# Layer 3 of a DLRM tower with activations as the stationary operand, results as columns

## Chip, cores and metric

One core of a Trainium2 chip runs the kernel. The metric is the device time of one launch in microseconds, the median of the runs. Lower is better.

## What is computed

A batch of 512 samples has one dense vector and 26 looked-up embedding vectors each. The pairwise dot products of the 27 vectors and the dense vector pass through three layers. The changed part is the last line.

```python
e = jnp.stack([tbl_0[ids[:, 0]], ..., tbl_25[ids[:, 25]]], axis=1)
T = jnp.concatenate([r_dense[:, None, :], e], axis=1)          # 512 x 27 x 128
Z = jnp.einsum('bnd,bmd->bnm', T, T)
z = Z[:, iu0, iu1]                                             # 351 pairs
h = jnp.concatenate([z, r_dense], axis=1)                      # 512 x 479
h = jnp.maximum(h @ W_top1 + b_top1, 0.0)                      # 512 x 512
h = jnp.maximum(h @ W_top2 + b_top2, 0.0)                      # 512 x 256
y = h @ W_top3                                                 # 512 x 1
```

Everything is fp32. W_top3 has 256 rows and one column.

## The kernel before

The batch is cut into 4 tiles of 128 samples (`TILES`, `LAST` = 3). The order of work on each engine is written out by hand, and the engines wait for each other through semaphores. In the first half, up to about 52 us, TensorE looks up 12 of the tables by one-hot matmuls (`look`, lines 369 and 377) while GpSimd gathers the rows of the others by indirect DMA. After it, each tile goes through the transposes (`turn`), the dot products (`gram_half`, line 400), the folding and moving of pairs by VectorE, ScalarE and GpSimd, and the layers.

All layers hold activations transposed: features on partitions, samples along the free dimension. Layer 1 writes 4 chunks of 128 features into PSUM, ScalarE's relu brings them to `h1` in SBUF. Layer 2 (line 444, for the last tile line 472) gives 2 chunks of 128 features; relu with the bias (lines 640 and 692) puts them into `h2`, 128 partitions x 2 chunks x 128 samples. Layer 3 contracts over the 256 features in two accumulating matmuls. `w3_sb` holds the weight column as 128 partitions x 2 chunks; a slice `w3_sb[:, k:k + 1]`, 128x1, is the stationary operand and `h2[:, k, :]`, 128x128, the moving one, so each tile's result is one row of 128 samples on partition 0.

Layer 3 of tiles 0 to 2 (`layer3`, line 452) goes into one PSUM bank, `y_ps`. Tile 2's call stands inside `layers_last`, between the second and the third chunk of the last tile's layer 1 (line 463). The last tile's own call (line 477) writes to `y_last_ps`, in the bank of the dot products. It waits for each chunk's relu separately (line 476).

VectorE copies the first three tiles' results (line 775) and then the last tile's (line 777) from PSUM to `y_sb`, a row of 512 elements on one partition; each copy adds 1 to `s_y`. SyncE has issued all its loads by then, the last at line 311. It waits until `s_y` is 2, writes the row with one transfer of 2 KB (line 313), and waits for that transfer (line 314). The barrier that closes the program comes next; its instructions carry line 159 in the profile. `y_sb` lies in the space of `table_sb[0]`, and the weights' tiles are named `w_sb` in the profile, b2's is `b_sb`.

Of the kernel before, what the change touches and what calls it, by code (L numbers as in the profile page):

```python
# [12 lines left out]
TILE = 128  # L13
TILES = BATCH // TILE
LAST = TILES - 1
# [7 lines left out]
CHUNKS1, CHUNKS2 = HIDDEN1 // 128, HIDDEN2 // 128  # L23
# [100 lines left out]
def low_pieces(g, c=CHUNKS):  # L124

    return CHUNKS // PIECE * g + -(-c // PIECE)
# [27 lines left out]
def build(nc, dense, ids, lookup_ids, row_ids, tables, stacked, w1, w2, b2, w3, choose, y):  # L154
# [4 lines left out]
    with ExitStack() as ctx:  # L159
        def sb(name, shape, dt=fp32):  # L160
            return ctx.enter_context(nc.sbuf_tensor(name, shape, dt))

        def ps(name, shape):
            return ctx.enter_context(nc.psum_tensor(name, shape, fp32))

        def sem(name):
            return ctx.enter_context(nc.semaphore(name))
# [5 lines left out]
        table_sb = [sb(f"table_sb{i}", [LOADED_PARTS, 2, CHUNKS, DIM]) for i in range(TABLE_RING)]  # L173
# [12 lines left out]
        w3_sb = sb("w3_sb", [128, CHUNKS2])  # L186
# [2 lines left out]
        assert FOLDED * GROUPS <= CHUNKS1 * DIM and TILE == DIM  # L189
        h1 = [table_sb[0][:, i, 0:CHUNKS1, :] for i in range(2)]  # L190
        h2 = table_sb[0][:, 0, CHUNKS1:CHUNKS1 + CHUNKS2, :]
        y_sb = table_sb[0][0:1, 1, CHUNKS1:2 * CHUNKS1, :].rearrange("p c d -> p (c d)")
        folded = [table_sb[1][:, i, 0:CHUNKS1, :].rearrange("p c d -> p (c d)")[:, 0:FOLDED * GROUPS]
                  .rearrange("p (c g) -> p c g", g=GROUPS) for i in range(2)]

# [1 line left out]
        gram = ps("gram", [128, 2, HALF, 32])  # L197
# [5 lines left out]
        y_ps = kept_ps[2]  # L203
        h2_ps = kept_ps[3]
        layer1_last_ps = [turned[0][:, 0, :], turned[1][:, 0, :], h1_ps[1][:, 0:TILE], h1_ps[0][:, 0:TILE]]
        y_last_ps = gram[:, 1].rearrange("p g c -> p (g c)")[0:1, 0:TILE]
        layer2_last_ps = [gram[:, 0].rearrange("p g c -> p (g c)")[:, 0:TILE], h2_ps[:, 0:TILE]]

        s_ids = sem("s_ids")
# [6 lines left out]
        s_out = sem("s_out")  # L216
# [26 lines left out]
        s_y = sem("s_y")  # L243
# [3 lines left out]
        def broadcast_ids(g):  # L247
            members = LOOK_GROUPS[g]
            a, n = members[0], len(members)
            slot, at = place(a)  # L250
            return ids_sb[slot][:, at:at + n, :], lookup_ids[a:a + n, :].partition_broadcast(LOADED_PARTS)
# [16 lines left out]
        @block.sync  # L268
        def _(sp):
            def load_ids(g):  # L270
                if g >= PLACES:

                    sp.wait_ge(s_onehot, CHUNKS * (g - 1))
                to, source = broadcast_ids(g)
                sp.dma_start(to, source).then_inc(s_lookup_ids[g], 16)

            def load_tables(g):
                if g >= TABLE_RING:

                    sp.wait_ge(s_low, low_pieces(g - 3))  # L280
                for i in LOOK_GROUPS[g]:
                    r = i * min(ROWS)
                    sp.dma_start(table_sb[(i // 2) % TABLE_RING][:, i % 2],
                                 stacked[r:r + LOADED_PARTS * CHUNKS, :].rearrange("(p c) d -> p c d", c=CHUNKS))\
                      .then_inc(s_table[g], 16)

            def load_first_tables(h):
                a, b = FIRST_LOADS[h]
                for i in LOOK_GROUPS[0]:
                    r = i * min(ROWS)  # L290
                    sp.dma_start(table_sb[0][:, i, a:b],
                                 stacked[r:r + LOADED_PARTS * CHUNKS, :].rearrange("(p c) d -> p c d", c=CHUNKS)[:, a:b])\
                      .then_inc(s_first_tables[h], 16)

            sp.dma_start(ids_all[:], ids).then_inc(s_ids, 16)
            load_first_tables(0)
            load_first_tables(1)
            load_ids(1)
            load_tables(1)
            sp.dma_start(dense_rows[:], dense.rearrange("(j p) d -> p j d", p=TILE)).then_inc(s_dense, 16)  # L300
            for g in range(2, NGROUPS):
                load_tables(g)
                load_ids(g)
            sp.dma_start(choose_sb[:], choose).then_inc(s_mask, 16)
            for k in range(K1):
                sp.wait_ge(s_onehot_read, W1_FROM + W1_SPACING * k)
                sp.dma_start(w1_sb[:, k, :], w1[:, k, :]).then_inc(s_w1, 16)
            sp.wait_ge(s_onehot_read, W2_FROM)
            sp.dma_start(w2_sb[:], w2.rearrange("(k p) n -> p k n", p=128)).then_inc(s_w2, 16)
            sp.dma_start(b2_sb[:], b2).then_inc(s_b2, 16)  # L310
            sp.dma_start(w3_sb[:], w3).then_inc(s_w3, 16)
            sp.wait_ge(s_y, 2)
            sp.dma_start(y.rearrange("b o -> o b"), y_sb[:]).then_inc(s_out, 16)
            sp.wait_ge(s_out, 16)

        @block.gpsimd
        def _(pool):
# [17 lines left out]
        def _(pe):  # L335
# [68 lines left out]
            def layer1_out(t, c):  # L404
                return layer1_last_ps[c] if t == LAST else h1_ps[t % 2][:, c * TILE:c * TILE + TILE]
# [43 lines left out]
            def layer3(t):  # L449
                pe.wait_ge(s_h2, t + 1)  # L450
                for k in range(CHUNKS2):
                    last = pe.matmul(y_ps[0:1, t * TILE:t * TILE + TILE], w3_sb[:, k:k + 1], h2[:, k, :],  # L452
                                     start=(k == 0), stop=(k == CHUNKS2 - 1))
                last.then_inc(s_y_ps, 1)

            def layers_last():
                t = LAST
                pe.wait_ge(s_pairs_act, t + 2)
                pe.wait_ge(s_pairs_dve, t + 2)
                pe.wait_ge(s_pairs_pool, 2)  # L460
                for c in range(CHUNKS1):
                    for k in range(SLABS):
                        last = pe.matmul(layer1_out(t, c), w1_sb[:, k, c * 128:c * 128 + 128], pairs[t % 2][:, k, :],  # L463
                                         start=False, stop=(k == SLABS - 1))
                    last.then_inc(s_h1_ps, 1)
                    if c == 1:
                        layer3(t - 1)
                for c in range(CHUNKS2):
                    for k in range(CHUNKS1):
                        if c == 0:  # L470
                            pe.wait_ge(s_h1, t + (k + 1))
                        last = pe.matmul(layer2_last_ps[c], w2_sb[:, k, c * 128:c * 128 + 128], h1[t % 2][:, k, :],  # L472
                                         start=(k == 0), stop=(k == CHUNKS1 - 1))
                    last.then_inc(s_h2_ps, 1)
                for k in range(CHUNKS2):
                    pe.wait_ge(s_h2, t + (k + 1))
                    last = pe.matmul(y_last_ps, w3_sb[:, k:k + 1], h2[:, k, :], start=(k == 0), stop=(k == CHUNKS2 - 1))
                last.then_inc(s_y_ps, 1)

            pe.wait_ge(s_identity, 2)  # L480
# [22 lines left out]
            g = NGROUPS - 1  # L503
# [23 lines left out]
            gram_half(2, 0)  # L527
            layer1_pairs(1, 0, 2)
            layer3(0)
            layer1_dense(2)  # L530
            gram_half(2, 1)
# [4 lines left out]
            turn(3, 2)  # L536
            layer1_pairs(2, 0, 2)
            layer3(1)
            turn(3, 3)
            gram_half(LAST, 0)  # L540
# [3 lines left out]
            layer1_dense_last(3, 4)  # L544
            layer2(2, 0, 2)
            layers_last()

        def set_columns(t, k):
# [146 lines left out]
        def _(dve):  # L695
# [76 lines left out]
                fold(LAST, h)  # L772
                move_half(LAST, h)
            dve.wait_ge(s_y_ps, LAST)
            dve.tensor_copy(y_sb[:, 0:LAST * TILE], y_ps[0:1, 0:LAST * TILE]).then_inc(s_y, 1)
            dve.wait_ge(s_y_ps, TILES)
            dve.tensor_copy(y_sb[:, LAST * TILE:], y_last_ps).then_inc(s_y, 1)


# [51 lines left out]
```

## Time and profile before

| | us |
|---|---|
| median of 3 runs | 103.19 |
| lowest and highest of them | 102.17, 103.87 |
| the profiled execution | 103.76 |
| its span, first to last instruction | 102.0 |
| PE busy | 95.1 |
| DVE busy | 66.3 |
| ACT busy | 57.1 |
| POOL busy | 60.5 |

The profile is of one execution. PE is TensorE's matmuls, PEld its weight loads, DVE is VectorE, ACT ScalarE, POOL GpSimd and SP SyncE. An engine's name with a q behind it is its sequencer, for DMA issues and semaphores among others. A row names the line of the kernel, the operation, output<-input by the program's names with shapes (partitions x elements; of a matmul, rows*columns of the stationary operand and then the moving one), and the times. The span leaves out what lies around the first and the last instruction, which is why the execution's own time is longer.

### The profile page before, as it was taken

Reading aid. Unit: us, or ns where it says so; the run is one execution under the profiler, and the core shown is the slowest. Engines: PE = TensorE matmul, PEld = TensorE weight load, DVE = VectorE, ACT = ScalarE, POOL = GpSimd, SP = SyncE. Lnnn points to the kernel's source line nnn. Section 1 sums busy time; section 2 is a strip of 40 time slices with the busy share of each in tenths; the row PEclk is TensorE's granted clock in tenths of the full one; section 3 lists DMA queues with packets and bytes.
Section 4 is the critical chain, followed back from the end, with each engine's and each line's share of the span. In section 5 each row is a group of like instructions: output and inputs, shape, how many; then the busy total and the mean of one; then the engine's idle time right before and its main releaser. Section 6 shows DMA issues by size and latency. Waiting matters only on the chain.

```text
span 102.0 us, 3466 instructions
## 1 busy us (share of the span) xinstructions
PE 95.1 (93%) x1516; PEld 81.7 (80%) x1516; DVE 66.3 (65%) x139; ACT 57.1 (56%) x96; POOL 60.5 (59%) x74
## 2 busy tenths in 40 slices
PE   3999999999999999999999899999997997988991
PEld 4996778888888888888898789889887985977880
DVE  2069999999999999999981903073304952737201
ACT  3225077999998993991902397149400880336230
POOL 2067777778777777777777777777777500314000
PEclk9999999999999999999999999999999999999999
DMA  2899999969949948964522222222222200000000
GB/s 74 240 376 411 366 382 328 391 148 278 394 95 275 394 97 280 289 192 156 146 58 58 51 55 58 58 51 58 51 58 66 51 18 0 6 6 0 6 0 1
DMA packets 7091, 15.35 MB, mean 151 GB/s; under 512 B 2051, under 2 KB 3331, under 8 KB 7076
## 3 DMA queue, kind: packets, MB, share of 16 engines
q1 hardware_dynamic: 4946, 10.80, 30.4%
q0 software_dynamic: 1856, 3.80, 14.6%
q10 hardware_dynamic: 274, 0.53, 1.5%
q8 instruction: 12, 0.20, 0.7%
q14 instruction: 3, 0.02, 0.1%
HBM read 15.12 MB, written 0.00 MB: 148 GB/s over the span
## 4 chain that ended last, share of the span: by engine, by line
PE 86%; DVE 7%; issue 4%; ACT 1%; POOL 1%; POOLq 0%; DVEq 0%; ACTq 0%
PE kept_ps L377 21%; PE kept_ps L369 21%; PE gram L400 12%; PE kept_ps L431 7%; PE turned L482 6%; PE turned L351 5%; DVE pairs L554 3%; PE kept_ps L413 3%; PE kept_ps L444 2%; PE kept_ps L452 2%; PE turned L463 2%; PE kept_ps L463 2%; DVE vectors L742 1%; PE kept_ps L472 1%; PE gram L472 1%
## 5 line engine op out<-in xcount | busy, mean ns | idle before, releaser
L330 POOL DMA_INDIRECT rows<-table,ids_all x58 | 57.7, 994 | 21.6 <-issue 17.1
L705 DVE TENSOR_SCALAR onehot<-ids_sb,row_ids_sb 125x1024 fp32r<-125x1024 int32 (+1 forms) x48 | 33.5, 738 | 3.7 <-DMA ids_sb<-lookup_ids 3.7
L369 PE MATMUL kept_ps<-onehot,high 125*128 125x512 f32 (+1 forms) x96 | 29.7, 391 | 0.1
L377 PE MATMUL kept_ps<-onehot,low 125*128 125x512 f32 (+1 forms) x96 | 29.3, 387 | 0.0
L377 PEld LDWEIGHTS kept_ps<-onehot,low 125*128 125x128 f32 x96 | 17.6, 188 | 4.2 <-DVE low L713 1.3
L369 PEld LDWEIGHTS kept_ps<-onehot,high 125*128 125x128 f32 x96 | 17.2, 188 | 2.8
L600 ACT COPY vectors<-kept_ps 128x512 f32<-128x512 f32 (+3 forms) x16 | 12.7, 904 | 7.5 <-PE kept_ps L377 7.5
L713 DVE TENSOR_TENSOR low<-table_sb,high 125x512 fp32r<-125x512 f32 x24 | 16.3, 680 | 0.6 <-ACT high L591 0.6
L723 DVE COPY table_sb<-gram 128x192 f32<-128x192 f32 x8 | 2.9, 356 | 19.6 <-PE gram L400 19.6
L611 ACT COPY vectors<-turned 128x512 f32<-128x512 f32 (+1 forms) x13 | 13.4, 1064 | 3.6 <-PE turned L351 3.6
L400 PE MATMUL gram<-vectors 128*32 128x27 f32 x1024 | 13.1, 195 | 2.1 <-issue 1.6
L400 PEld LDWEIGHTS gram<-vectors 128*32 128x32 f32 x1024 | 11.0, 109 | 4.6 <-issue 3.4
L554 ACT COPY pairs<-table_sb 32x96 f32<-32x96 f32 (+3 forms) x34 | 8.7, 257 | 6.9 <-DVE table_sb L728 6.6
L586 ACT CAST high<-table_sb 125x2048 fp32r<-125x2048 f32 x5 | 9.8, 1951 | 2.7 <-DMA table_sb<-stacked 2.7
L431 PE MATMUL kept_ps<-pairs,w_sb 128*128 128x128 f32 x72 | 9.4, 281 | 0.0
L351 PE MATMUL turned<-identity,rows 128*128 128x128 f32 x58 | 8.8, 275 | 0.2 <-DVE vectors L742 0.2
L554 DVE COPY pairs<-table_sb 32x96 f32<-32x96 f32 (+3 forms) x36 | 8.5, 237 | 0.7
L431 PEld LDWEIGHTS kept_ps<-pairs,w_sb 128*128 128x128 f32 x72 | 8.5, 192 | 0.1
L554 POOL COPY pairs<-table_sb 32x48 f32<-32x48 f32 (+1 forms) x10 | 2.2, 218 | 10.7 <-DVE table_sb L728 10.4
L351 PEld LDWEIGHTS turned<-identity,rows 128*128 128x128 f32 x58 | 7.0, 141 | 1.7 <-issue 0.6
L633 ACT ACTIVATE table_sb<-kept_ps 128x512 f32<-128x512 f32 x3 | 1.8, 598 | 10.4 <-PE kept_ps L431 10.3
L482 PE MATMUL turned<-identity 128*128 128x128 f32 x30 | 6.1, 393 | 1.5 <-POOL identity L320 1.5
(48 smaller groups left out, 65.7 us busy)
## 6 DMA issues: line engine op xcount, KB each, us to landing
table_sb<-stacked SPq DMA_DIRECT2D x10, 512.0 KB, 7.2
ids_sb<-lookup_ids SPq DMA_DIRECT2D x5, 512.0 KB, 4.6
w_sb<-w SPq DMA_DIRECT2D x4, 256.0 KB, 4.3
rows<-table,ids_all POOLq DMA_INDIRECT x58, 4.3
table_sb<-stacked SPq DMA_DIRECT2D x2, 384.0 KB, 5.6
ids_sb<-lookup_ids ACTq DMA_DIRECT2D x1, 512.0 KB, 4.5
w_sb<-w SPq DMA_DIRECT2D x1, 512.0 KB, 4.1
table_sb<-stacked SPq DMA_DIRECT2D x2, 128.0 KB, 4.6
```

The costliest lines, as they stand in the source:

```text
L330: pool.indirect_dma_start(rows[:, t % ROW_TILES, g, :], None, tables[tile_tables(t)[g]], bass.IndirectOffsetOnAxis(ids_all[:, first_id + g ...
L351: last = pe.transpose(turned[n % 2][:, i, :], rows[:, t % ROW_TILES, g, :], identity[:])
L369: pe.matmul(bank(i)[:, first:], high[slot][:, at, c, :], onehot[:, n % ONEHOT_RING, j, first:], start=(c == 0), stop=False)
L377: last = pe.matmul(bank(i)[:, first:], low[slot][:, at, c, :], onehot[:, n % ONEHOT_RING, j, first:], start=False, stop=(c == CHUNKS - 1))
L400: last = pe.matmul(gram[q * QUAD:q * QUAD + QUAD, h, g, 0:VECTORS], v, v[:, 0:VECTORS], start=True, stop=True)
L431: last = pe.matmul(layer1_out(t, c), w1_sb[:, k, c * 128:c * 128 + 128], pairs[t % 2][:, k, :], start=False, stop=ends_bank)
L482: pe.transpose(turned[1][:, j % SET, :], identity[:], identity[:])
L554: return copy(pairs[t % 2][s * QUAD:s * QUAD + slab_rows(s), :, q * GROUPS + a:q * GROUPS + b], folded[t % 2][q * QUAD:q * QUAD + slab_row ...
L600: act.copy(vectors[:, a:b, column], bank(i)[:, a:b]).then_inc(s_kept_act, 1)
L611: act.copy(set_columns(t, k), turned[n % 2][:, 0:len(tile_set(t, k)), :]).then_inc(s_vec, 1)
L705: dve.tensor_scalar(onehot[:, chunk % ONEHOT_RING, 0:n, first:], ids_sb[slot][0:TABLE_PARTS, at:at + n, first:], row_ids_sb[:, c:c + 1], N ...
L713: dve.tensor_tensor(low_place(g)[:, :, c:e], table_place(g)[:, :, c:e], high_place(g)[:, :, c:e].bitcast(fp32), ALU.subtract).then_inc(s_l ...
```

## The change

In layer 3 the operands change places: `h2[:, k, :]`, 128x128, is stationary and `w3_sb[:, k:k + 1]`, 128x1, moves. A tile's result is then a column, one sample on each of 128 partitions. `y_ps` uses 3 columns, `y_last_ps` one, and `y_sb` is 128 partitions x 4. The copies take 128x3 and 128x1 elements. SyncE writes the columns of the first three tiles after the first copy and the last column after the second one, each element of 4 bytes apart, and waits for both. The output tensor is the same.

```diff
-        y_sb = table_sb[0][0:1, 1, CHUNKS1:2 * CHUNKS1, :].rearrange("p c d -> p (c d)")
+        y_sb = table_sb[0][:, 1, CHUNKS1, 0:TILES]
...
-        y_last_ps = gram[:, 1].rearrange("p g c -> p (g c)")[0:1, 0:TILE]
+        y_last_ps = gram[:, 1].rearrange("p g c -> p (g c)")[:, 0:1]
...
+            y_columns = y.rearrange("(t p) o -> p (t o)", p=TILE)
+            sp.wait_ge(s_y, 1)
+            sp.dma_start(y_columns[:, 0:LAST], y_sb[:, 0:LAST], allow_slow_non_contiguous=True).then_inc(s_out, 16)
             sp.wait_ge(s_y, 2)
-            sp.dma_start(y.rearrange("b o -> o b"), y_sb[:]).then_inc(s_out, 16)
-            sp.wait_ge(s_out, 16)
+            sp.dma_start(y_columns[:, LAST:TILES], y_sb[:, LAST:TILES], allow_slow_non_contiguous=True).then_inc(s_out, 16)
+            sp.wait_ge(s_out, 32)
...
-                    last = pe.matmul(y_ps[0:1, t * TILE:t * TILE + TILE], w3_sb[:, k:k + 1], h2[:, k, :],
+                    last = pe.matmul(y_ps[:, t:t + 1], h2[:, k, :], w3_sb[:, k:k + 1],
...
-                    last = pe.matmul(y_last_ps, w3_sb[:, k:k + 1], h2[:, k, :], start=(k == 0), stop=(k == CHUNKS2 - 1))
+                    last = pe.matmul(y_last_ps, h2[:, k, :], w3_sb[:, k:k + 1], start=(k == 0), stop=(k == CHUNKS2 - 1))
...
-            dve.tensor_copy(y_sb[:, 0:LAST * TILE], y_ps[0:1, 0:LAST * TILE]).then_inc(s_y, 1)
+            dve.tensor_copy(y_sb[:, 0:LAST], y_ps[:, 0:LAST]).then_inc(s_y, 1)
             dve.wait_ge(s_y_ps, TILES)
-            dve.tensor_copy(y_sb[:, LAST * TILE:], y_last_ps).then_inc(s_y, 1)
+            dve.tensor_copy(y_sb[:, LAST:TILES], y_last_ps).then_inc(s_y, 1)
```

## Rows read from the trace of the kernel before

**Rows 1.** The page: engines' shares, granted clock in 40 slices, chain by engine.
```profile
PE 95.1 (93%) x1516; PEld 81.7 (80%) x1516; DVE 66.3 (65%) x139; ACT 57.1 (56%) x96; POOL 60.5 (59%) x74
...
PEclk9999999999999999999999999999999999999999
...
PE 86%; DVE 7%; issue 4%; ACT 1%; POOL 1%; POOLq 0%; DVEq 0%; ACTq 0%
```

**Rows 2.** Chain in order of time, from 95 us: start us, us, what.
```profile
95.38 0.53 PE kept_ps L452 x4
...
99.27 0.38 ACT table_sb L692
...
99.68 0.39 PE gram L477 x2
...
100.10 0.28 DVE table_sb L777
```

**Rows 3.** Timeline from 95 us: start us, us, engine, line, operation, [idle before].
```profile
95.31 0.30 PEld L452 LDWEIGHTS kept_ps<-table_sb,w_sb 128*1 128x1 f32 x4
...
95.83 1.42 PEld L463 LDWEIGHTS kept_ps<-pairs,w_sb 128*128 128x128 f32 x12 [0.22 <-issue]
...
95.94 0.55 DVE L775 COPY table_sb<-kept_ps 1x384 f32<-1x384 f32 x1 [2.24 <-PE kept_ps L452]
...
98.06 0.97 PEld L472 LDWEIGHTS kept_ps<-table_sb,w_sb 128*128 128x128 f32 x8
98.17 1.06 PE L472 MATMUL kept_ps<-table_sb,w_sb 128*128 128x128 f32 x8
...
99.68 0.09 PEld L477 LDWEIGHTS gram<-table_sb,w_sb 128*1 128x1 f32 x2 [0.44 <-ACT table_sb L692]
100.10 0.28 DVE L777 COPY table_sb<-gram 1x128 f32<-1x128 f32 x1 [3.61 <-PE gram L477]
100.41 0.32 SPq L313 DMA_DIRECT2D y<-table_sb  x1
```

**Rows 4.** Waits of SyncE, then its first instruction of the closing line 159.
```profile
SPq L159 <- DMA y<-table_sb: 0.8, 1, 0.8
...
L159 SPq COMPARE_BRANCH  x1: 32/32/32, 101.6 to 101.6; - x1
```

**Rows 5.** Groups by line and form: count | busy us, mean ns | idle before.
```profile
L472 PEld LDWEIGHTS kept_ps<-table_sb,w_sb 128*128 128x128 f32 x8 | 1.0, 192 | 0.0
...
L472 PE MATMUL kept_ps<-table_sb,w_sb 128*128 128x128 f32 x8 | 1.1, 275 | 0.0
L400 PE MATMUL gram<-vectors 128*32 128x27 f32 x1024 | 13.1, 195 | 2.1 <-issue 1.6
L723 DVE COPY table_sb<-gram 128x192 f32<-128x192 f32 x8 | 2.9, 356 | 19.6 <-PE gram L400 19.6
L775 DVE COPY table_sb<-kept_ps 1x384 f32<-1x384 f32 x1 | 0.5, 546 | 2.2 <-PE kept_ps L452 2.2
```

**Rows 6.** DMA in 40 slices, windows 101.0 to 101.4 us and 1.0 to 2.0 us.
```profile
GB/s 0 0 0 0 0 0 0 0 0 0 0 0 0 0 0 205 0 0 0 0 0 0 0 0 0 0 0 0 0 0 0 0 0 0 0 0 0 0 0 0
DMA packets 2, 0.00 MB, mean 5 GB/s; under 512 B 1, under 2 KB 1, under 8 KB 2
...
GB/s 0 0 0 0 0 0 0 0 0 0 0 0 0 0 0 0 0 0 0 0 0 0 0 0 0 0 0 0 0 0 0 492 328 164 164 0 164 328 0 655
```

**Rows 7.** Timeline of DMA issues: the first of ScalarE, the last loads of SyncE.
```profile
0.74 0.40 ACTq L576 DMA_DIRECT2D ids_sb<-lookup_ids  x1
...
46.21 0.38 SPq L309 DMA_DIRECT2D w_sb<-w  x1
46.63 0.51 SPq L310 DMA_DIRECT2D b_sb<-b  x1
47.18 0.97 SPq L311 DMA_DIRECT2D w_sb<-w  x1
```

**Rows 8.** The page, DMA issues: KB each, median us from issue to landing.
```profile
w_sb<-w SPq DMA_DIRECT2D x1, 512.0 KB, 4.1
...
b_sb<-b SPq DMA_DIRECT2D x1, 1.0 KB, 3.9
w_sb<-w SPq DMA_DIRECT2D x1, 1.0 KB, 3.7
```

## The prediction

> **What bounds the kernel.** I read the page first. PE is busy for 93% of the span at the full granted clock (2.4 GHz) in every slice, and the chain that ended last is 86% PE [rows 1]. So the question is whether the change touches PE's work, and what follows PE's last matmul, since after it nothing overlaps. The chain in order of time shows that end: layer 3 of batch tile 2 is on PE's path at 95.38 us, the last relu ends at 99.64, the two last passes of layer 3 take PE to 100.07, and the copy of their result to SBUF runs from 100.10 to 100.38 [rows 2]. The timeline puts the store's issue at 100.41 and its end at 100.73 [rows 3]. SyncE then waits 0.8 us for the transfer; its next instruction stands at 101.6 [rows 4], and the kernel's closing barrier ends the span at 102.0. From the start of the issue to SyncE's release are thus about 1.16 us (0.32 issue, 0.84 wait), with about 0.4 us of barrier behind it. The profiled execution took 103.76 us, 1.8 more than its span; the median of the runs shown is 103.19 us. I add differences of the span to that median.
>
> The reader is to see two places: four layer 3 calls on PE, and the serial tail copy, issue, transfer.
>
> **PE's layer 3 calls.** An fp32 matmul here runs as two passes, each with a weight load of its own: layer 3 of one tile is 2 instructions in the code and 4 in the trace. Before, each pass loads 1 column (about 80 ns) and streams 128. After, each loads 128 columns and streams 1. For the load of 128 columns, layer 2's rows are the price: 8 loads of 192 ns each fill 0.97 us, so their pitch is (0.97 - 0.19) / 7 = 0.11 us, and a matmul starts 0.11 us after its load [rows 3, 5]. The old calls took 0.53 us for 4 passes on the chain [rows 2], of which the next line's load starts at 95.83, 0.52 us after the first load at 95.31 [rows 3]: 0.13 us each. The new ones are bound by loads at 0.11 each, 4 x 0.11 = 0.44 us, and the load of the next line's weights, which used to lie under a long matmul, then comes fifth in that row of loads. The old sequence had the same one-pass overlap. Bounds for each of the calls for tiles 0 to 2: 0.09 us gained (0.53 - 0.44), or 0.08 us a pass lost if a load's whole 192 ns stood open instead of the pitch, 0.3 us a call. I take 0, because loads and matmuls of 128 columns alternate at one common pitch in the layer 2 row, so exchanging which of the two is long changes nothing.
>
> The last call counts only from the last relu. Its first half (chunk 0) is ready early: that relu ended before layer 2's second group did, and its two loads of 0.11 fit in the 0.35 us or so that PE idles before 99.64 [rows 2, 3]. For the second half: load at 99.68, second load and first matmul at 99.79, second matmul at 99.90. Its duration with 1 column: 128 columns in two fp32 passes take 275 ns each and 27 columns 195 ns [rows 5], 0.8 ns a column, so 1 column is about 174 ns. End: 99.90 + 0.17 = 100.07 us, which is where it ends now. The load moves onto the path (+0.22 for two) and the streaming leaves it (about as much). Taken: 0, bounds -0.1 and +0.15 (two loads at 192 ns).
>
> **The copies.** The copies of 1x384 and of 1x128 took 546 and 279 ns [rows 3, 5]: 1.04 ns an element in a partition, so one element costs 279 - 127 x 1.04 = 147 ns. That 128 partitions cost no more than one is shown by the 128x192 copy out of PSUM, 356 ns where the line through those two gives 346 [rows 5]. The last copy is on the path: **-0.13 us**. The first, at 95.94, falls by 0.4 us, but nothing waits for it before the store, so it brings nothing.
>
> **The first store (new).** It carries 384 elements of 4 bytes, written as single runs, since neighbours in a partition lie 128 elements apart in y. SyncE can issue it at about 96.1 us. Behind it in SyncE's queue is only the last store's wait, which is met near 100.25. No other transfer needs the queue. So 4.1 us cover it. If each 128 of its elements take what a whole transfer of 128 small runs takes below (0.4 us) on top of one latency, it is done by 98.5. Taken: 0. With the cover gone it would cost the part that runs past 100.25, priced in a rival.
>
> **The last store.** Now: one run of 2 KB from one partition. The profile's DMA window shows it in one 10 ns slice, at 101.15 us, 0.42 us after its issue ended; both of its packets lie in a window of 0.4 us [rows 6]. After: 128 runs of 4 bytes, one from each partition. No row shows a small write to memory, so I go by 128-partition loads, in four parts.
> - Issue. Such issues took 0.38, 0.40 and 0.51 us, against 0.32; the 0.97 is of one pushed in behind two others that were not yet through [rows 6, 7]. Taken +0.06 (0 to 0.2).
> - First packet. The transfer issued at 0.74 on idle DMA engines ended its issue at 1.14 and moved first in the slice at 1.775, 0.63 us later, against 0.42 [rows 6, 7]. Part of this is reading memory, which the store doesn't do. Taken +0.1 (0 to 0.21).
> - The runs themselves. Three loads were issued one behind the other at 46.21, 46.63 and 47.18 and landed 4.1, 3.9 and 3.7 us later [rows 7, 8], that is at 50.3, 50.5 and 50.9. The last two are 128 runs of 8 bytes each, and each adds 0.2 and 0.4 us to its predecessor. Taken +0.25 net of the one packet that goes away (0.1 to 0.4).
> - Confirmation of the writes. In place of one engine's answer SyncE waits for several. No row bounds it from below; taken +0.1. Bound above for the whole transfer: the 3.7 us from issue to landing of the 1 KB load [rows 8], which would be +2.5 us.
>
> Sum of the store: +0.5 us, so about 1.65 us from issue to release where it took 1.16. The wait for both stores instead of one costs nothing of its own as long as the first has landed.
>
> The rows price the last store by loads. Beside them stands a rule of the Trainium skill (DMA: Bandwidth & Descriptors, section Specifications): transfers under 512 bytes make the DMA engine read, modify and write. No run so far shows whether that happens here. By the 0.2 us that the same page gives for an average memory access, an estimate, one more read would make the sum 0.2 us larger. The same page (Rules for kernel authors) advises against a last dimension that isn't contiguous, since each element becomes a run of its own; that rule speaks against this change, and its worst form is the slow-store rival below.
>
> **Total:** -0.13 + 0.5 + 0 = +0.4 us. Span 102.0 becomes 102.4, the time 103.19 becomes **103.6 us**.
>
> **The rivals.**
> - *The store costs nothing more* (0.17). The single run's 1.16 us is mostly fixed latency (its packets take under 0.1 us), and 16 engines share the 128 runs. Against it: the later first packet of the 128-partition transfer. Then only the copy counts: 103.19 - 0.13 = 103.1 us.
> - *Slow small writes* (0.10), the one that ends on the other side. Place: between the last issue and SyncE's release. If it takes the 3.7 us of the small load, the change costs 2.54 - 0.13 = 2.4 us: 105.6 us. It decides the verdict from 1.16 + 0.13 + 2.06 = 3.35 us on (2% of 103.19 is 2.06). For it: small loads never landed sooner than 3.7 us. Against it: those stood behind a 512 KB load that itself landed at 50.3, so most of their 3.7 us is queueing, and the present store needs 1.16.
> - *Open weight loads* (0.08). If with 1-column matmuls each load's full 192 ns stands on PE's path: 3 calls x 4 x 0.08 + 2 x 0.08 = 1.1 us, 104.7 us. Against it: the pitch of 0.11 in layer 2, with loads ahead of running matmuls.
> - *The first store is still running* (0.05). If its 384 runs need over 4.1 us, the last one queues behind them; at 3.7 us for the first 128 and 0.4 for each further it would be out at 96.1 + 4.5 = 100.6, and the last one at 0.3 to 1 us later: about 104.5 us.
>
> **How the numbers follow.** The forecast has 0.60. Faster by over 2% (below 101.1) needs more than removing the whole store's wait: 0.03, for the scatter of the runs, which spread over 1.7 us. Slower by over 2% (above 105.25) is the slow store and a little of the others: 0.11. Within 2%, about what a measurement of this kernel can tell from no change: 0.86. The range takes in the no-cost case with the scatter below it (103.1 - 0.6 = 102.5), and above it the weight loads and the queueing case; it ends at 105.1, which leaves the slow store out.
>
> **What the profile of the changed kernel would show.** Right: the four layer 3 calls with loads of 192 ns at a pitch of 0.11 us and matmuls near 175 ns; the layer 3 call for tile 2 still 0.45 to 0.55 us; last matmul end about 0.4 us after the last relu; last copy near 0.15 us; first store issued near 96.1 and landed before 99; last store 1.5 to 1.9 us from issue to release. Wrong: the last matmul ending over 0.55 us after the relu (weight loads open), a copy over 0.2 us, a last store under 1.3 or over 2.2 us, or anything before 95 us that moved by more than 0.2 us.

## The result and the profile after

| | us |
|---|---|
| before, median of 6 runs | 103.59 (102.17 to 104.22) |
| after, median of 6 runs | 109.17 (107.34 to 110.08) |
| the profiled execution after, its span | 110.08, 108.3 |

The ratio is 1.047, 95% interval 1.041 to 1.054: the change makes the kernel 4.7% slower, and the time lies above the predicted range. Where a kernel's executions fall into two groups, a faster and a slower one, the ratio goes by the faster, here three of the six after (107.34 to 108.95 us), so it is less than the quotient of the medians, 1.054. The profiled execution is the longest of the six; its tail is read here, not its total.

The page of the changed kernel: the engines' shares, the granted clock in 40 slices, the chain by engine, and the DMA issues with KB each and us from issue to landing.

```profile
PE 94.4 (87%) x1516; PEld 82.4 (76%) x1516; DVE 65.6 (61%) x139; ACT 57.0 (53%) x96; POOL 61.0 (56%) x74
...
PEclk9999999999999999999999999999999999999955
...
y<-table_sb SPq DMA_DIRECT2D x1, 1.5 KB, 9.1
y<-table_sb SPq DMA_DIRECT2D x1, 0.5 KB, 7.2
```

The engines' busy times are those of [rows 1] within 1 us; all that grew is the span. The clock's lower level (1.2 GHz) stands in the last two slices, from about 103 us, when TensorE has had nothing to do since 100.45; no work is left that it could slow. The profile gives the two stores 9.1 and 7.2 us from issue to landing. Both stores add to one semaphore, `s_out`, and the profile counts the first 16 of its 32 landings, up to 105.7 us, to the first store and the others, up to 107.9, to the last. So 9.1 us is the least that the first can have taken, and 7.2 the most for the last.

The chain in order of time, from layer 3 of tile 2 on (start us, us, what), to be held against [rows 2]:

```profile
96.02 0.34 PE kept_ps L455 x4
96.36 1.45 PE kept_ps L466 x12
...
99.63 0.38 ACT table_sb L695
...
100.05 0.40 PE gram L480 x2
...
100.47 0.16 DVE table_sb L780
```

The timeline of the same stretch, against [rows 3]:

```profile
94.41 1.42 PEld L466 LDWEIGHTS turned<-pairs,w_sb 128*128 128x128 f32 x12 [0.54 <-ACT pairs L557]
...
95.74 0.53 PEld L455 LDWEIGHTS kept_ps<-w_sb,table_sb 128*128 128x128 f32 x4
...
96.19 1.42 PEld L466 LDWEIGHTS kept_ps<-pairs,w_sb 128*128 128x128 f32 x12
...
96.58 0.40 SPq L314 DMA_DIRECT2D y<-table_sb  x1
...
100.04 0.30 PEld L480 LDWEIGHTS gram<-w_sb,table_sb 128*128 128x128 f32 x2 [0.42 <-ACT table_sb L695]
...
100.47 0.16 DVE L780 COPY table_sb<-gram 128x1 f32<-128x1 f32 x1 [3.91 <-PE gram L480]
100.65 0.34 SPq L316 DMA_DIRECT2D y<-table_sb  x1
```

The waits of SyncE, against [rows 4]:

```profile
SPq L159 <- DMA y<-table_sb: 6.9, 1, 6.9
...
SPq L316 <- DVE table_sb L780: 3.7, 1, 3.7
```

From the end of the last relu to the end of the last matmul are 0.43 us before and 0.44 after. The copy went from 0.28 to 0.16, the issue from 0.32 to 0.34. The wait for the transfer went from 0.8 to 6.9 us: +6.1. Between the two profiled executions the span grew by 6.3 us: this 6.1, less 0.12 for the copy, and 0.36 that the last relu ended later. The medians differ by 5.6 us, less than the wait alone grew, since the profiled execution is the longest.

The DMA windows tell when the elements left. The first is 97 to 98 us, the second 101 to 102 us, in 40 slices of 25 ns:

```profile
GB/s 0 0 0 0 0 0 0 0 0 0 0 0 0 0 0 0 0 0 0 0 3 5 6 7 8 7 8 8 6 4 2 1 0 0 0 0 0 0 0 0
DMA packets 400, 0.00 MB, mean 2 GB/s; under 512 B 400, under 2 KB 400, under 8 KB 400
...
GB/s 0 0 0 0 0 0 0 0 0 0 0 0 0 0 0 0 0 0 0 1 4 5 3 4 3 2 1 0 0 0 0 0 0 0 0 0 0 0 0 0
DMA packets 144, 0.00 MB, mean 1 GB/s; under 512 B 144, under 2 KB 144, under 8 KB 144
```

400 packets are 384 elements and one more for each of 16 engines; 144 are 128 and 16. The packets of the last store are all off by 101.7, and SyncE is released at 107.9 us, 6.2 later. The time is lost after the DMA engines have sent the data, before the semaphore tells that the writes are done. This wait is called the confirmation here.

### The profile page after: what moved, and what is told of

Its sections match the earlier page's. It is cut to its first block, busy times and chain, and to the rows that moved or that the text cites. A ratio compares the mean times of both kernels' runs of the same rounds, so it can differ in the third digit from the quotient of the medians.

```text
span 108.3 us, 3467 instructions
## 1 busy us (share of the span) xinstructions
PE 94.4 (87%) x1516; PEld 82.4 (76%) x1516; DVE 65.6 (61%) x139; ACT 57.0 (53%) x96; POOL 61.0 (56%) x74
## 4 chain that ended last, share of the span: by engine, by line
PE 77%; DMA 6%; issue 4%; DVE 2%; SPq 2%; ACT 1%; ACTq 0%
PE kept_ps L372 19%; PE kept_ps L380 19%; PE gram L403 12%; PE kept_ps L434 8%; DMA table_sb<-stacked 6%; PE turned L354 6%; PE kept_ps L447 4%; PE kept_ps L416 3%; PE turned L466 1%; PE kept_ps L466 1%; DVE pairs L557 1%; SPq L291 1%; PE kept_ps L455 1%; PE kept_ps L475 1%; PE gram L475 1%
```

## The experiments

There are three questions: is it the stores alone, does the last one stand behind the first, and what makes such a store slow. Where a kernel has only one store, it is issued after the last copy. SyncE's wait in the profile is the measure: 0.8 us with one run of 2 KB [rows 4].

### The new TensorE work without the new stores

```diff
-            sp.wait_ge(s_y, 1)
-            sp.dma_start(y_columns[:, 0:LAST], y_sb[:, 0:LAST], allow_slow_non_contiguous=True).then_inc(s_out, 16)
+            y_row = table_sb[0][0:1, 1, CHUNKS1:2 * CHUNKS1, :].rearrange("p c d -> p (c d)")
...
-            sp.dma_start(y_columns[:, LAST:TILES], y_sb[:, LAST:TILES], allow_slow_non_contiguous=True).then_inc(s_out, 16)
-            sp.wait_ge(s_out, 32)
+            sp.dma_start(y.rearrange("b o -> o b"), y_row).then_inc(s_out, 16)
+            sp.wait_ge(s_out, 16)
```

> The changed TensorE and VectorE work alone: layer 3 with activations stationary, column results and the small copies, but the store is one run of 2 KB from partition 0 as in the kernel before, so what is written is not the results. If all the loss is in the stores: the transfer takes about 1.2 us from issue to release again, and the time is that of the kernel before less 0.1 to 0.4 us (copy 0.12 us shorter, layer 3 of tile 2 up to 0.19 us shorter on the chain). If weight loads of 128 columns cost TensorE time: up to 1 us slower than the kernel before.

Measured: 102.7 us against 103.34, ratio 0.994 (0.988 to 0.999). Wait of SyncE:

```profile
SPq L159 <- DMA y<-table_sb: 0.8, 1, 0.8
```

So the layer 3 calls and the copies bring a small gain, 0.6 us (0.1 to 1.2), and the whole loss is the stores'.

### Two stores, of rows

```diff
+            y_row = y.rearrange("b o -> o b")
+            sp.wait_ge(s_y, 1)
+            sp.dma_start(y_row[:, 0:LAST * TILE], y_sb[:, 0:LAST * TILE]).then_inc(s_out, 16)
...
-            sp.dma_start(y.rearrange("b o -> o b"), y_sb[:]).then_inc(s_out, 16)
-            sp.wait_ge(s_out, 16)
+            sp.dma_start(y_row[:, LAST * TILE:], y_sb[:, LAST * TILE:]).then_inc(s_out, 16)
+            sp.wait_ge(s_out, 32)
```

> The kernel before with its one store made two: a run of 1.5 KB after the first copy, a run of 512 bytes after the second. If two transfers as such cost something (the wait for two, the second behind the first): slower by up to 1 us. If only the number of small writes counts: no difference that can be measured, since the first is issued about 4 us ahead, and the last run is shorter by 1.5 KB, which its packet of 0.085 us shows is worth 0.06 us at most.

Measured: ratio 1.001 (0.995 to 1.006). Two transfers instead of one cost nothing that can be measured.

### Without the first store, and both in one

```diff
-            sp.wait_ge(s_y, 1)
-            sp.dma_start(y_columns[:, 0:LAST], y_sb[:, 0:LAST], allow_slow_non_contiguous=True).then_inc(s_out, 16)
...
-            sp.wait_ge(s_out, 32)
+            sp.wait_ge(s_out, 16)
```

> The changed kernel without its first store: the results of the first three tiles are computed and copied, but not written to memory; only the last column, 128 elements of 4 bytes, is stored. In the changed kernel the packets of the 384 elements moved at 97.5 us and landed at 105.7, those of the 128 at 101.3 to 101.7 and landed at 107.9, 2.2 us later. Theory A (small writes are worked off one by one, at about 17 to 20 ns each, and the last store stands behind the first): 128 x 0.017 to 0.020 = 2.2 to 2.6 us plus 0.4 to 1.6 us of latency after its packets, landing at 104 to 105.5, time 3 us (2.4 to 3.9) below the changed kernel, still 1.5 to 3 us above the kernel before. Theory B (any store of small runs has a confirmation latency of 6 to 8 us, whatever stands ahead): landing still 7 us after the issue, no change against the changed kernel. Theory C (the time is lost elsewhere, on TensorE or by a clock): no change either, and the wait of SyncE for the transfer stays short.

The other one, from the changed kernel too:

```diff
-            sp.wait_ge(s_y, 1)
-            sp.dma_start(y_columns[:, 0:LAST], y_sb[:, 0:LAST], allow_slow_non_contiguous=True).then_inc(s_out, 16)
...
-            sp.dma_start(y_columns[:, LAST:TILES], y_sb[:, LAST:TILES], allow_slow_non_contiguous=True).then_inc(s_out, 16)
-            sp.wait_ge(s_out, 32)
+            sp.dma_start(y_columns, y_sb, allow_slow_non_contiguous=True).then_inc(s_out, 16)
+            sp.wait_ge(s_out, 16)
```

> The changed kernel with its two stores made one: all 512 elements of 4 bytes in one transfer after the last copy. Theory A (17 to 20 ns a write, one after the other): 512 x 0.017 to 0.020 = 8.7 to 10.2 us plus 0.4 to 1.6 us after packets at about 101.5, so 10 to 12 us from issue to release, 3 to 4 us slower than the changed kernel and 8 to 10 us slower than the kernel before. Theory B (fixed latency for each store of small runs): 7 to 9 us from issue to landing, within 2% of the changed kernel.

Without the first store: 109.88 us, ratio 1.060 (1.048 to 1.072). With all 512 elements in one: 112.73 us, ratio 1.092 (1.079 to 1.104). The waits, in this order:

```profile
SPq L159 <- DMA y<-table_sb: 7.1, 1, 7.1
```

```profile
SPq L159 <- DMA y<-table_sb: 10.6, 1, 10.6
```

Theory A is half wrong. The first store does not hold up SyncE's release: without it the wait is the same, 7.1 against 6.9 us. Its figure for 512 elements came out, 11.0 us from issue to release (10 to 12 forecast), but not as a price per write, as 128 writes wait 7.1 us already. Theory B, a fixed latency for small runs, fits the first but not the growth by 3.5 us of the second. Theory C is out, as the time stands in SyncE's wait for the transfer. So the question became what the small writes run into.

### Where the elements go

The last column's store alone, into a scratch area in memory with room between the elements, or to another place in SBUF. The edit for 64 bytes; for 512 the shape is [128, 128], and for SBUF the target is a tile `other_sb` of [128, 1]:

```diff
+        scratch = nc.dram_tensor("scratch", [128, 16], fp32, kind="Internal").ap()
...
-            sp.dma_start(y_columns[:, LAST:TILES], y_sb[:, LAST:TILES], allow_slow_non_contiguous=True).then_inc(s_out, 16)
+            sp.dma_start(scratch[:, 0:1], y_sb[:, LAST:TILES], allow_slow_non_contiguous=True).then_inc(s_out, 16)
```

> The kernel with the last column's store alone, but the 128 elements of 4 bytes go to a scratch area in memory, 64 bytes apart, instead of side by side into y (y is not written). With them side by side the store's packets moved at 101.3 to 101.5 us and its 16 engines' landings came at 103.1 to 107.9, SyncE waiting 7.1 us. Theory A2 (writes into one small block of memory wait for each other, 50 ns each: 128 x 0.05 = 6.4 us, all of y's 512-byte column in one or few blocks): with 64 bytes between them the wait falls to 1 to 3 us and the time to 104 to 106. Theory B2 (each write under some size costs a round trip, wherever it goes): the wait stays at 6.5 to 7.5 us and the time at 109 to 110.

> As with 64 bytes, but the 128 elements lie 512 bytes apart (y is not written). Theory A2: wait of SyncE 1 to 2 us, time 104 to 105; if the block is larger than 64 bytes, this one is faster than the one with 64 bytes. Theory B2: wait unchanged, about 7 us.

> The last column's 128 elements of 4 bytes are copied by the same kind of transfer to another place in SBUF instead of to memory (y is not written). Packets and engines are the same, only the target differs. Theory D (the cost is the DMA engines' or the issue's, for 128 runs of 4 bytes from 128 partitions): wait about 7 us as before. Theories A2 and B2 (the cost arises at the memory): wait 0.8 to 1.5 us, time 103 to 104.

Measured: 103.11, 102.97 and 103.16 us, ratios 0.994 (0.989 to 0.998), 0.993 (0.987 to 0.999) and 0.997 (0.991 to 1.002). The waits, 64 bytes first, then 512, then SBUF:

```profile
SPq L159 <- DMA scratch<-table_sb: 1.1, 1, 1.1
```

```profile
SPq L159 <- DMA scratch<-table_sb: 1.1, 1, 1.1
```

```profile
SPq L159 <- DMA other_sb<-table_sb: 1.2, 1, 1.2
```

The packets of the store with 64 bytes, in the window 100.5 to 101.5 us, in slices of 25 ns:

```profile
GB/s 0 0 0 0 0 0 1 4 5 3 4 3 2 1 0 0 0 0 0 0 0 0 0 0 0 0 0 0 0 0 0 0 0 0 0 0 0 0 0 0
DMA packets 144, 0.00 MB, mean 1 GB/s; under 512 B 144, under 2 KB 144, under 8 KB 144
```

They go as those of the changed kernel's last store do: 144, off within 0.2 us. But SyncE is released 0.4 us after them, not 6.2. The same 128 elements of 4 bytes from the same 128 partitions cost 0.3 us more than one run of 2 KB once they lie apart. Theories B2 (a price for every small write) and D (the DMA engines) are out: elements that are neighbours in memory hold each other up. That these elements go to `scratch` and the slow ones to y is not the reason: below, close neighbours in `scratch` are slow too, and the version at the end is quick in y.

### How close, and who writes

Elements 8 and 16 bytes apart (scratch of [128, 2] and of [128, 4], its first column), and the column side by side in y from 127 partitions:

```diff
-            sp.dma_start(y_columns[:, LAST:TILES], y_sb[:, LAST:TILES], allow_slow_non_contiguous=True).then_inc(s_out, 16)
+            sp.dma_start(y_columns[0:TILE - 1, LAST:TILES], y_sb[0:TILE - 1, LAST:TILES], allow_slow_non_contiguous=True).then_inc(s_out, 16)
```

> The last column's store alone, its 128 elements of 4 bytes 8 bytes apart in a scratch area (y is not written). Side by side SyncE waited 7.1 us, 64 bytes apart 1.1 us. Adjacent partitions in fours belong to one engine, so side by side 64 bytes hold 16 writes of four engines. Theory E (each write that falls into a block of 64 bytes already being written costs about 0.4 us: 16 x 0.4 = 6.4): 8 writes a block, wait 1.1 + 3.0 = about 4 us, time near 106. Theory F (only writes of different engines into one block collide): two engines a block where there were four, wait between 1.1 and 4 us. Theory G (collisions only within 16 bytes): two writes in each 16 bytes where there were four, wait 2.5 to 4.5 us.

> As before with 16 bytes between the elements: 4 writes in 64 bytes, all of one engine, one write in each 16 bytes (y is not written). Theory E: wait 1.1 + 4/16 x 6 = 2.6 us. Theories F and G: wait 1.1 us, as with runs of 16 bytes side by side.

> The last column's store alone, side by side in y as in the changed kernel, but of 127 elements: a number of partitions that 16, 8, 4 and 2 don't divide, so that one DMA engine should write all of them (one y element and the first three tiles' are not written). Theory F (different engines' writes into one block collide): the wait falls to 1 to 2.5 us. Theories E and G (it is the number of writes in the block, whoever makes them): wait 6 to 8 us. If the semaphore's events still show 16 landings spread over time, the transfer was split anyway and nothing is decided.

Measured: 105.56 us (ratio 1.024, 1.017 to 1.030, of two executions), 103.23 us (0.997, 0.993 to 1.002) and 109.99 us (1.067, 1.056 to 1.077, of two executions). The waits of the first two:

```profile
SPq L159 <- DMA scratch<-table_sb: 2.6, 1, 2.6
```

```profile
SPq L159 <- DMA scratch<-table_sb: 1.1, 1, 1.1
```

The third one, its packets in the window 99 to 100 us and its wait:

```profile
DMA packets 128, 0.00 MB, mean 1 GB/s; under 512 B 128, under 2 KB 128, under 8 KB 128
...
SPq L159 <- DMA y<-table_sb: 8.4, 1, 8.4
```

128 packets are 127 elements and one more, so one engine wrote them all; this takes it 0.7 us where 16 engines took 0.2. SyncE waited 8.4 us: engines that meet in one place are not needed, and theory F is out. So is theory E, which had 2.6 us for 16 bytes where 1.1 were measured. From 16 bytes apart on, nothing is lost.

### Longer runs, fewer elements, groups

128 runs of 16 bytes side by side (`scratch` of [128, 4] from `y_sb`), 128 runs of 8 bytes (`scratch` of [128, 2] from `y_sb[:, 2:4]`), and the column's first 32 elements (`y_columns[0:32, LAST:TILES]`).

> One store after the last copy of 128 runs of 16 bytes, one from each partition, side by side in a scratch area of 2 KB (y is not written). The single store of the same 2 KB as 512 runs of 4 bytes waited 10.6 us, that of 128 runs of 4 bytes in 512 bytes waited 7.1 us. Theory A2 with blocks of 512 bytes: 32 writes a block at 50 ns, 1.6 us, wait 2 to 3 us. Theory A2 with blocks of 64 bytes: the same four engines' worth of neighbours, 4 writes a block where there were 16, wait 2 to 3 us too. Theory B2 (a price for each write under some size): 128 writes again, wait about 7 us, time 109 to 110.

> One store of 128 runs of 8 bytes side by side (scratch area of 1 KB, y is not written): 8 writes to each 64 bytes, 2 to each 16 bytes, as with 4-byte elements 8 bytes apart, where SyncE waited 2.6 us. Theories G and E2, if only the count of writes in a place matters: 2.6 us again (2 to 3.3). If a write of 8 bytes fills its unit of memory and needs no reading of it: 1.1 us.

> The last column's store with its first 32 elements only, side by side in y: 128 bytes, still 16 writes to each 64 bytes and 4 to each 16 (the rest of y is not written). With 128 elements SyncE waited 7.1 us, 6.0 more than without collisions. Theory H (collisions are served one after the other for the whole transfer): a quarter of the extra, wait 1.1 + 1.5 = 2.6 us. Theory I (places in memory are served side by side, each taking 0.4 us a write for its 16 writes): wait about 7 us whatever the number of places.

Measured: 103.3 us (0.996, 0.992 to 1.001) for the 16-byte runs, 103.21 us for the profiled execution of the 8-byte runs (the other one took 105.0, too far apart for a ratio), and 104.64 us for 32 elements (1.016, 0.997 to 1.036, of two executions). For the last two only the waits of one profile each tell something. The waits in this order:

```profile
SPq L159 <- DMA scratch<-table_sb: 1.1, 1, 1.1
```

```profile
SPq L159 <- DMA scratch<-table_sb: 2.3, 1, 2.3
```

```profile
SPq L159 <- DMA y<-table_sb: 2.8, 1, 2.8
```

The 16-byte runs wait 1.1 us where theory A2 had 2 to 3. 8-byte runs side by side wait about as long as 4-byte elements 8 bytes apart (2.3 and 2.6): the distance between the starts of the writes counts, not their length. 32 elements side by side wait 1.7 us over the 1.1, 128 wait 6.0 over it: theory H, about a quarter of it for a quarter of the writes (2.6 forecast, 2.8 measured). But H does not reach to 512: these wait 9.5 over the 1.1, where four times 6.0 would be 24. In that store each partition writes to four places 512 bytes apart; no run tells whether such places are served side by side.

Then 128 elements in dense groups with empty memory behind each. Four, eight and sixteen to a group, from 32, 16 and 8 partitions, a group every 64, 128 and 256 bytes. The edit for four:

```diff
+        scratch = nc.dram_tensor("scratch", [32, 16], fp32, kind="Internal").ap()
...
-            sp.dma_start(y_columns[:, LAST:TILES], y_sb[:, LAST:TILES], allow_slow_non_contiguous=True).then_inc(s_out, 16)
+            sp.dma_start(scratch[:, 0:4], table_sb[0][0:32, 1, CHUNKS1, 0:8:2], allow_slow_non_contiguous=True).then_inc(s_out, 16)
```

> One store of 128 elements of 4 bytes, but four from each of 32 partitions, each group of four side by side in memory and the groups 64 bytes apart (scratch area, y is not written, the elements are not results). 32 blocks of 64 bytes get 4 writes each, all within 16 bytes. 4 writes to 64 bytes spread 16 bytes apart cost nothing (SyncE waited 1.1 us), the dense column of 128 writes cost 7.1 us. Theory G (writes collide that fall into the same 16 bytes): 4 in each 16 bytes as in the dense column, wait 4 to 8 us. Theory E2 (more than 4 writes into 64 bytes are needed): wait 1.1 us, time that of the kernel before.

> One store of 128 elements of 4 bytes, eight from each of 16 partitions, side by side, the groups of eight 128 bytes apart (scratch area, y is not written, the elements are not results). So far 4 writes to 64 bytes cost nothing (SyncE waited 1.1 us) and 8 writes to 64 bytes cost 1.2 to 1.5 us more. Here every second block of 64 bytes gets 8 writes and the one between gets none: 8 to 128 bytes, as many as in the kernels that cost nothing. If the place is 64 bytes or less: wait 2.3 to 3.5 us. If it is 128 bytes or more: wait 1.1 us.

> One store of 128 elements of 4 bytes, sixteen side by side from each of 8 partitions, the groups 256 bytes apart (scratch area, y is not written, the elements are not results). Eight in 128 bytes cost nothing, sixteen in 128 bytes (elements 8 bytes apart) cost SyncE 1.5 us more than the 1.1 us. If the place is 128 bytes: sixteen in one, wait 2 to 3.5 us. If it is 256 bytes or more: 16 to 256 bytes, as thin as in the kernels that cost nothing, wait 1.1 to 1.3 us. Half as many DMA engines write here, since only 8 partitions take part, which may add 0.1 us.

And all 512 elements, 16 bytes apart (`scratch` of [128, 4, 4], `scratch[:, :, 0]` from `y_sb`):

> One store of all four columns, 512 elements of 4 bytes, 16 bytes apart (scratch area of 8 KB, y is not written). Side by side the same 512 waited 10.6 us. If only the density counts: wait 1.1 to 1.5 us. If the number of small writes counts as well: 2 us or more.

Measured for the groups: 102.89, 102.72 and 103.38 us, all three ratios between 0.994 and 0.998 with intervals from 0.987 to 1.003. Waits for four, eight, sixteen to a group, and for the 512 elements (its profiled execution took 103.65 us):

```profile
SPq L159 <- DMA scratch<-table_sb: 1.1, 1, 1.1
```

```profile
SPq L159 <- DMA scratch<-table_sb: 1.1, 1, 1.1
```

```profile
SPq L159 <- DMA scratch<-table_sb: 1.0, 1, 1.0
```

```profile
SPq L159 <- DMA scratch<-table_sb: 2.5, 1, 2.5
```

Theory G (writes into the same 16 bytes) is out, since four side by side in a group cost nothing. Places of 64 and of 128 bytes are out as well: with 8 writes in 64 bytes or 16 in 128, there is no cost while the memory behind them stays empty. Two readings are left. One is the mean density, by which all runs of 128 writes agree: one write to 16 bytes or thinner costs nothing, one to 8 bytes 1.2 to 1.5 us, one to 4 bytes 6.0 us. The other is a place of 256 bytes, which the last of the groups left open: 16 writes in one cost nothing, 32 cost 1.2 to 1.7 us, the 32 elements side by side among them, and 64 cost 6.0. No run tells the two apart. The number counts too: 512 writes 16 bytes apart cost 1.4 us, 0.3 of which is that their last packets leave later (1.0 us after the issue ended, where it was 0.7). How number and distance combine, and in what part of the memory system the writes queue, stays open.

### A version that beats both

Tile t takes the samples 4p + t, so that partition p's four results are neighbours in y. One store after the last copy, in place of the changed kernel's two; the ids are laid out in that order ahead of the launch, outside the measured time.

```diff
-            sp.dma_start(dense_rows[:], dense.rearrange("(j p) d -> p j d", p=TILE)).then_inc(s_dense, 16)
+            sp.dma_start(dense_rows[:], dense.rearrange("(p j) d -> p j d", j=TILES)).then_inc(s_dense, 16)
...
-            y_columns = y.rearrange("(t p) o -> p (t o)", p=TILE)
+            y_columns = y.rearrange("(p t) o -> p (t o)", t=TILES)
...
+            sp.dma_start(y_columns, y_sb).then_inc(s_out, 16)
...
+    ids = np.asarray(inputs["ids"]).reshape(TILE, TILES, TABLES).transpose(1, 0, 2).reshape(BATCH, TABLES)
```

> A version meant to beat both: layer 3 by columns as in the changed kernel, but tile t holds the samples 4p + t instead of 128t + p (dense rows are loaded with 4 neighbours to a partition, the ids are laid out in that order ahead of the launch), so that partition p's four results are neighbours in y, and one store after the last copy writes 128 runs of 16 bytes. By the kernel with such runs in a scratch area, which waited 1.1 us and took 0.996 times the kernel before (0.992 to 1.001), this one takes 0.995 (0.990 to 1.000): copy 0.12 us shorter, layer 3 of tile 2 up to 0.2 us shorter, the store 0.1 to 0.25 us longer. If writes to y collide whatever their length, it is at 106 us or above.

Measured: 102.8 us against 103.47, ratio 0.994 (0.990 to 0.998). The chain's end and the wait:

```profile
98.44 0.40 PE gram L478 x2
...
98.86 0.16 DVE table_sb L778
...
SPq L159 <- DMA y<-table_sb: 1.1, 1, 1.1
```

The results stand in columns, and the store's wait is back to 1.1 us: 128 runs of 16 bytes instead of 512 of 4. The gain over the kernel before is 0.6%, small, but its interval leaves out 1. The store has no part in it, as it waits 0.3 us longer than the single run; the kernel with the new TensorE work alone gained as much. This version also loads the dense rows in longer runs, and what that is worth was not tested alone.

## Why the prediction was wrong

- **The failed step: the last store's price.** It had the store at 1.65 us from issue to release, 0.5 more than before; the profile has 0.34 + 6.9 = 7.2, 6.1 more. Of its four parts, issue (0.34, forecast 0.38) and first packet (slice at 101.475, 0.49 us after the issue ended, forecast 0.52) held, and so did the packets themselves, off within 0.2 us. The fourth, "Confirmation of the writes", was taken as +0.1 and is the whole miss: from the last packet to the release are 6.2 us, where it was 0.3 to 0.4 for the single run. The runs showed why: the elements lie side by side in memory. 16 bytes apart or more, the same store waits 1.1 us.
- **The bound above was no bound.** The sum took 3.7 us, the small load's time, as the most the store could need. That row is of reading 128 runs of 8 bytes; the trace held no small write at all. Writing 128 elements of 4 bytes side by side takes 7.2 us, twice as long, though writing 128 runs of 8 bytes takes only 2.6 (0.33 issue, 2.3 wait). The range ended at 105.1 and left even that rival out.
- **The rival "slow small writes"** had the right place and the right sign, with a chance of 0.10 and 2.5 us where 6.1 were measured. The argument against it, that the small loads' 3.7 us were mostly queueing, said nothing about writes.
- **The rule on transfers under 512 bytes** (the Trainium skill, DMA: Bandwidth & Descriptors, section Specifications), with an estimate of 0.2 us for one more read: 128 elements 64 bytes apart cost 0.3 us more than one run, which looks near it. But most of it, 0.2 us, lies before the last packet is off (0.5 us after the issue ended with one run, 0.7 with 128), and from there to the release it is 0.3 to 0.4 us in both. So no run here shows that read. The 6 us of the packed column are not one more read either.
- **Its rule against a last dimension that isn't contiguous** (the Trainium skill, the same page, Rules for kernel authors) points the right way: 144 packets where there were 2. Its remedy, to rearrange until neighbours form longer runs, is what the faster version does.
- **The first store.** "Taken: 0" is right in its effect and wrong in its reason. It landed at 105.7 at the earliest, not before 99, so the 4.1 us of cover didn't hold; but removing it changes nothing (wait 7.1 against 6.9). The rival built on it had its condition met, over 4.1 us, and its effect not: the last store did not queue behind the first. The zero came out by luck.
- **The copies.** 0.28 to 0.16 us, forecast 0.15: right.
- **The last layer 3 call.** 0.44 us from relu to last matmul, as before (0.43): the exchange of a long stream for a long load is even, as worked out. The four loads of a call keep the pitch of 0.11 us (0.53 us in all), which refutes the rival of open weight loads. The last matmul with one column took 169 ns, forecast 174; most of the others are recorded with 250, and not with 175.
- **The other layer 3 calls** were taken as 0, with at most 0.09 us gained each. Around tile 2's call the loads of the two line 463 groups start 93.77 and 95.83 before, 2.06 us apart; after they start 94.41 and 96.19, 1.78 apart: 0.28 us gained. Before, the loads idled 0.22 us ahead of the next line's [rows 3]; after, no such gap stands there. That gap was in the rows, and the sum by pitches passed over it. Three such calls and the copy would make 1.0 us; the kernel with the new TensorE work alone gained 0.6 (0.1 to 1.2). They can explain it, but no run takes them one by one.
- **A sign that misled.** The prediction called it wrong if anything before 95 us moved by more than 0.2. The line 463 group of the last tile did, from 93.77 to 94.41. In the kernel with the same TensorE work and the store of one run it starts at 92.06, so a sign this fine is within what separates one execution from another.

## What to carry to other kernels

A small store at the end of a kernel is paid in full, and its price here is the confirmation, not the bytes: read the wait behind the last issue. Don't write single elements from many partitions side by side into memory; give each partition a run of 16 bytes or more, by choosing which samples a partition holds. A load's time is no bound for a store, nor is the price of 8-byte runs one for single elements; where the trace has no row for the direction and the run length, the range has to say so.

## What was not expected

128 writes of 4 bytes take 1.1 us to be confirmed at 16 bytes apart or more, 2.6 us at 8 and 7.1 us side by side, though their packets leave within 0.2 us in all these cases. One DMA engine alone gives 8.4 us for 127 of them, so the engines don't have to compete for it. The same elements to SBUF take 1.2 us. And a store of 384 such elements under way does not delay the next one: SyncE waits the same with and without it.
